# Row maxima one block further ahead, key loads split up, GpSimd selects on the diagonal, and the closing layer norm inside the layer loop

## The chip, the cores and the metric

The kernel runs on one core of a Trainium2 chip. The metric is the device time of one launch in microseconds. Before the change three timed runs gave 2288.20, 2286.68 and 2292.41 us (median 2288.2). The profile is of one further execution, which took 2297.92 us; its span, from the first to the last instruction, is 2294.1 us.

## What is computed

The input x has 2048 rows of 128 numbers. A first block adds to x the layer norm of a causal attention with 16 heads of 8 dimensions; a second adds to that the layer norm of six layers, each a windowed attention (16 heads of 64, windows of 32 keys) and a gated feed-forward net. Cut to what the change touches:

```python
def _L0_attn_ref(x, w_attn, w_proj):                 # first block
    qkv = jnp.einsum('btc,oc->bto', x, w_attn)
    ...                                              # 16 heads of DK = 8
    attn = jnp.einsum('bhqd,bhkd->bhqk', q, k) * DK ** (-0.5)
    mask = jnp.triu(jnp.ones((t, t), dtype=bool), k=1)
    attn = jnp.where(mask, -jnp.inf, attn)           # later keys count nothing
    attn = jax.nn.softmax(attn, axis=-1)
    out = jnp.einsum('bhqk,bhkd->bhqd', attn, v)
    ...
    return jnp.einsum('btc,oc->bto', out, w_proj)

x = L0_attn_x
x = x + _layernorm(_L0_attn_ref(_layernorm(x, axis=-1), ...), axis=-1)
x = x + _layernorm(_L0_ffn_ref(_layernorm(x, axis=-1), ...), axis=-1)   # six layers in _L0_ffn_ref
return x
```

## The kernel before

The program has four stages, each a block of its own with a barrier and a clearing of semaphores behind it: the causal attention (to about 536 us of the span), a short stage that turns its heads back, projects and normalises (to about 576 us), the six layers (to about 2276 us), and a last stage with the closing layer norm.

**The causal attention.** The 2048 queries are four chunks of 512. A *block* is one chunk and four heads, so there are 16 blocks; blocks 0 to 3 are chunk 0, 4 to 7 chunk 1, and so on. Block b has `steps_of(b)` = 4, 8, 12 or 16 steps, one for each 128 keys up to the end of its chunk; its last four steps are on the diagonal. Each step does three things: `scores_kq` (L599) multiplies keys by queries for the four heads into two pairs of PSUM banks, `st`, keys on partitions; ScalarE takes the exponential of each pair into `probs` (L524), two instructions a step; `values` (L617) multiplies the probabilities by the values into `o`. TensorE runs the values of a step behind the scores of the next one.

The softmax subtracts a row's maximum, and that maximum must be there before the exponential. So each block also has *units*: `scores_qk` (L573) computes the scores the other way round, queries on partitions, for 128 queries of one head against up to 512 keys, into one of three banks `sc`, and VectorE reduces the unit to its maximum (`maxima`, L449). Blocks of chunk 0 to 3 have 16, 32, 48 and 64 units, 640 in all; a unit on the diagonal has 128 to 512 keys and one mask product more (L589). When a block's units are done, VectorE reduces them once more (`row_max`), TensorE turns the result (`turn_max`, L593), ScalarE copies it (`copy_max`), GpSimd splits it into three bf16 parts (`split_max`, L405 to L416), and SyncE writes these by DMA into three more rows of the block's queries (`place_max`, L352), where the product with three rows of ones subtracts them. `scores_kq` of a block's first step waits for that (`m_placed`).

Later keys are masked by a second product: on a diagonal step `scores_kq` adds `ident_bf` times `mask_kq`, 128 columns wide, to each head's scores (L612), 16 blocks x 4 steps x 4 heads = 256 of them.

**The order of the work.** TensorE's order is written out by the planner `lay_out` (L258): 26 units are put in front of block 0 (`FIRST`), the turn of block 0's maxima behind the first 20 of them (`FIRST_TURN`); after that it walks over blocks, steps and five places of a step (ahead of each head's `scores_kq`, and ahead of `values`), and puts units in as long as a bank is free by its own costs, at most to three blocks ahead, and all that are due. A turn goes in at the latest at the end of step 2 of the block before. ScalarE follows the same table; GpSimd splits the blocks' maxima one after the other.

**The queues.** All DMAs of this stage are issued by SyncE, in the order of L358 to L380. The split queries and keys go out to DRAM (`store_queries`, `store_keys`) and come back with the parts arranged for the products (`load_queries` for a block, `load_keys` for a chunk, three DMAs of 384 KB). The keys of chunk 0 are loaded whole ahead of the first unit, those of chunk 1 ahead of `place_max(0)`, those of chunks 2 and 3 behind `place_max(1)`.

**The six layers** run in slots over tiles of 128 rows; the feed-forward net of a chunk runs two chunks behind, and writes the stream `Y` with `add_ffn` (L1173). In the drain behind the last tile the engines have less and less to do: the net of the last chunk ends alone. Only then does the last stage begin: TensorE turns `Y` back (L1545), VectorE takes statistics, GpSimd a power, VectorE normalises (L149) and adds (L1559) for four groups of 512 rows, and SyncE stores each group (L1573).

## Time and profile before

| | us |
|---|---|
| median of three timed runs | 2288.2 (2286.68 to 2292.41) |
| the profiled execution | 2297.92 |
| its span | 2294.1 |
| TensorE busy | 2142.2 (93%) |
| VectorE busy | 1943.0 (85%) |
| ScalarE busy | 1773.8 (77%) |
| GpSimd busy | 1152.2 (50%) |

The shares are means over stages with different limits. In rows of slices each digit is the busy share of one fortieth of the span (57.35 us) in tenths; the clock row gives the clock that TensorE was granted, in tenths of 2.4 GHz. In rows of groups and of the timeline, the brackets give the idle time of the engine ahead of an instruction and what ended it. TensorE's loads of weights (PEld) overlap its products (PE).

### The profile page before, as it was taken

Reading aid. Unit: us, or ns where it says so; the run is one execution under the profiler, and the core shown is the slowest. Engines: PE = TensorE matmul, PEld = TensorE weight load, DVE = VectorE, ACT = ScalarE, POOL = GpSimd, SP = SyncE. Lnnn points to the kernel's source line nnn. Section 1 sums busy time; section 2 is a strip of 40 time slices with the busy share of each in tenths; the row PEclk is TensorE's granted clock in tenths of the full one; section 3 lists DMA queues with packets and bytes.
Section 4 is the critical chain, followed back from the end, with each engine's and each line's share of the span. In section 5 each row is a group of like instructions: output and inputs, shape, how many; then the busy total and the mean of one; then the engine's idle time right before and its main releaser. Section 6 shows DMA issues by size and latency. Waiting matters only on the chain. (4 is left out here: it accounts for less than half of the span.)

```text
span 2294.1 us, 54326 instructions
## 1 busy us (share of the span) xinstructions
PE 2142.2 (93%) x21396; PEld 1312.6 (57%) x21396; DVE 1943.0 (85%) x2696; ACT 1773.8 (77%) x2166; POOL 1152.2 (50%) x507
## 2 busy tenths in 40 slices
PE   5899999996699999999999999999999999999994
PEld 2333333323276666666666666666666666766662
DVE  6588899904599999989998999989999899999983
ACT  2345556694488899899898899889999899899872
POOL 1000000002476676766766766756766666767640
PEclk7689999998799999999999999999999999999998
DMA  5200000003011111111211111111111111211110
GB/s 144 54 16 12 12 6 12 1 1 90 10 44 33 29 57 47 48 29 29 65 39 39 38 38 47 47 39 29 56 41 36 41 36 47 57 35 36 35 29 28
DMA packets 54860, 88.07 MB, mean 38 GB/s; under 512 B 16265, under 2 KB 37575, under 8 KB 54599
## 3 DMA queue, kind: packets, MB, share of 16 engines
q1 hardware_dynamic: 54599, 84.46, 13.3%
q8 instruction: 180, 2.95, 0.5%
q14 instruction: 81, 0.66, 0.1%
HBM read 29.51 MB, written 4.19 MB: 15 GB/s over the span
## 5 line engine op out<-in xcount | busy, mean ns | idle before, releaser
L969 POOL TENSOR_TENSOR prod_s<-qk_n,tab 128x1024 f32<-128x1024 f32 x192 | 450.6, 2369 | 506.1 <-DVE qk_n L1104 506.1
L1371 PE MATMUL pj<-wqkv_sb,xs 128*128 128x512 f32 x1152 | 574.4, 622 | 15.8 <-ACT xs L1227 10.4
L1053 POOL TENSOR_TENSOR rnorm<-ssum,minus_half 128x32 f32<-128x32 f32 x96 | 521.4, 5431 | 20.3 <-DVE ssum L1098 20.1
L524 ACT ACTIVATE probs<-st 128x1024 f32<-128x1024 f32 (+3 forms) x320 | 272.3, 895 | 207.6 <-PE st L612 105.9
L453 DVE TENSOR_REDUCE mpart<-sc 128x1 f32<-128x512 f32 (+3 forms) x640 | 347.6, 604 | 79.0 <-PE sc L589 49.4
L1371 PEld LDWEIGHTS pj<-wqkv_sb,xs 128*128 128x128 f32 x1152 | 198.6, 192 | 181.8 <-issue 156.0
L1118 DVE TENSOR_TENSOR prod_c<-prod_c,prod_s 128x1024 f32<-128x1024 f32 x192 | 234.9, 1224 | 5.6 <-POOL prod_s L969 2.3
L1111 DVE TENSOR_TENSOR prod_c<-qk_n,tab 128x1024 f32<-128x1024 f32 x192 | 234.6, 1222 | 3.3
L1092 DVE TENSOR_REDUCE ssum<-squares 128x16 f32<-128x1024 f32 x192 | 224.7, 1212 | 10.4 <-ACT squares L1238 10.4
L1380 PEld LDWEIGHTS tb<-ident,prod_c 128*128 128x128 f32 x1536 | 177.0, 141 | 88.5 <-issue 78.7
L410 POOL CAST nm<-negm 16x128 bf16<-16x128 f32 x16 | 4.5, 281 | 433.5 <-ACT negm L503 433.5
L586 PE MATMUL sc<-k_rows,q_rows 72*128 72x512 bf16 (+3 forms) x640 | 207.6, 376 | 14.0 <-DMA q_rows<-q_parts 5.4
L1238 ACT ACTIVATE squares<-pj 128x1024 f32<-128x1024 f32 x192 | 197.0, 1026 | 29.4 <-PE pj L1371 27.1
L1380 PE MATMUL tb<-ident,prod_c 128*128 128x128 f32 x1536 | 201.2, 274 | 19.2 <-ACT qbd L1252 17.0
L1399 PEld LDWEIGHTS sb<-kt,qbd 128*64 128x64 f32 x6144 | 192.4, 138 | 41.1 <-issue 41.1
L1425 PEld LDWEIGHTS ub<-ptbd,v_odd 128*64 128x64 f32 x3072 | 157.5, 138 | 87.4 <-issue 83.6
L1399 PE MATMUL sb<-kt,qbd 128*64 128x64 f32 x6144 | 205.7, 225 | 0.0
L607 PE MATMUL st<-q_rows,k_rows 75*128 75x512 bf16 (+3 forms) x640 | 188.3, 362 | 18.1 <-DMA q_rows<-nm 15.7
L1425 PE MATMUL ub<-ptbd,v_odd 128*64 128x64 f32 x3072 | 190.9, 226 | 14.4 <-issue 7.3
L1252 ACT ACTIVATE qbd<-tb 64x1024 f32<-64x1024 f32 x192 | 194.9, 1015 | 9.3 <-PE tb L1380 8.2
L1279 ACT ACTIVATE ptbd<-ub 64x1024 f32<-64x1024 f32 x192 | 195.3, 1017 | 2.5 <-PE ub L1410 1.3
L1433 PE MATMUL ub<-ot,wo_sb 128*128 128x128 f32 x1536 | 187.3, 275 | 2.5 <-ACT ot L1286 2.5
(134 smaller groups left out, 3800.0 us busy)
## 6 DMA issues: line engine op xcount, KB each, us to landing
v_odd<-v_even SPq DMA_DIRECT2D x96, 384.0 KB, 3.5
v_odd<-v_even SPq DMA_DIRECT2D x96, 128.0 KB, 3.4
wqkv_sb<-in_L_ffn_Wqkv_dram SPq DMA_DIRECT2D x18, 512.0 KB, 3.7
q_rows<-q_parts SPq DMA_DIRECT2D x48, 96.0 KB
k_rows<-k_parts SPq DMA_DIRECT2D x12, 384.0 KB
wo_sb<-in_L_ffn_Wo_dram SPq DMA_DIRECT2D x6, 512.0 KB, 4.0
rot<-const_rot_dram SPq DMA_DIRECT2D x1, 2048.0 KB, 10.7
w_sb<-in_L_ffn_W_dram SPq DMA_DIRECT2D x6, 341.0 KB
```

Of the source, the lines that this page charges most:

```text
L453: v.tensor_reduce(mpart[b % 2][:, 4 * hh + ii, kc:kc + 1], sc_bank[unit_slot[k] % SC][:, 0:width(ii, kc, chunk_of(b))], AX.X, ALU.max).the ...
L524: a.activation(probs[n % 2][:, 2 * r:2 * r + 2, off:BANK], st_bank[r][:, :, off:BANK], ACT.Exp, scale=float(DK) ** -0.5).then_inc(exp_done ...
L586: mm = pe.matmul(bank[:, 0:n], q[0:QROWS, hh, ii * P:(ii + 1) * P], k_rows[0:QROWS, kc, h, 0:n], start=True, stop=not last, skip_group_che ...
L969: eng.tensor_tensor(dst[:, :, ::-1, :], src, table.broadcast_to([P, HEADS, 2, DIM_HEAD // 2]), ALU.mult).then_inc(sin_done[p], 1)
L1053: g.tensor_tensor(rnorm[:].rearrange("p k h -> p (k h)"), ssum[:].rearrange("p k h -> p (k h)"), minus_half[:, 0:2 * HEADS], ALU.pow).then ...
L1092: v.tensor_reduce(ssum[:, p, :], squares[p][:], AX.X, ALU.add).then_inc(summed[p], 1)
L1111: v.tensor_tensor(prod_c[p][:], qk_n[p][:], tab[s][:, 2 * p, :].unsqueeze(1).broadcast_to([P, HEADS, DIM_HEAD]), ALU.mult).then_inc(cos_do ...
L1118: v.tensor_tensor(prod_c[p][:], prod_c[p][:], prod_s[p][:], ALU.add).then_inc(added[p], 1)
L1371: last = pe.matmul(pj[:, r * BANK:(r + 1) * BANK], xs[s][:], wqkv_sb[:, cols], start=True, stop=True)
L1380: last = pe.transpose(tb[:, a * P:(a + 1) * P], prod_c[p][:].rearrange("p h d -> p (h d)")[:, a * P:(a + 1) * P], ident[:])
L1399: last = pe.matmul(sb_[64 * g:64 * g + 64, col:col + 2 * WINDOW], qbd[:, pair, win, :, :].rearrange("p h q -> p (h q)"), kt[s][:, pair, wi ...
L1425: last = pe.matmul(dst, vals[:, col:col + DIM_HEAD], ptbd[:, pair, g, :, h * WINDOW:(h + 1) * WINDOW], start=True, stop=True, skip_group_c ...
```

## The change

- The planner puts 32 units in front of block 0 instead of 26. It counts the time that `place_max` takes (`PLACING`), lets units fill it, and puts a turn in as soon as the block's maxima are made, ahead of further units, instead of late. Followed through its own integer arithmetic it places the turns of blocks 1 to 15 in step 0 or 1 of the block before, where they stood at the end of step 2 (but for the last). When blocks 4, 8 and 12 begin, 109, 272 and 517 units stand ahead in TensorE's order, instead of 107, 268 and 510. The last unit stands in step 8 of block 13 instead of step 9.
- The keys of chunk 0 are loaded by four heads (`load_first_keys`), each quarter behind the block's queries. `place_max(0)` is issued ahead of the queries of block 3 and of the keys of chunk 1; the keys of chunks 2 and 3 are issued in the loop, at blocks 4 and 6.
- The 256 mask products of `scores_kq` go. Instead GpSimd sets the probabilities of later keys to zero after the exponential (`keep_earlier`): on each of the 64 diagonal steps two selects of 128 partitions x 2 heads x 128 columns, f32, in place. `values` waits for them on those steps. They stand in GpSimd's queue with `split_max`, in the order of steps.
- The last stage goes, with its barrier. Its work stands in the drain of the six layers, behind slots: groups 0 and 1 in the third slot of the first drain chunk, group 2 in the fourth, group 3 in the fourth slot of the second, right behind the last `add_ffn`. The turns use the banks `pj` and `tb`.

```diff
-            FIRST, FIRST_TURN = 26, 20
+            FIRST, FIRST_TURN = 32, 20
+
+            PLACING = 28 * BANK
...
+                for n, (kind, which) in enumerate(users):
+                    if n >= SC:
+                        now = max(now, freed[-SC] + 200)
+                    if kind == "turn":
+                        now += 300
+                        freed.append(now + 2000)
+                        placed = {0: now + PLACING}
+                        continue
...
+                            begins = placed[b] if j == 0 and place == 0 else now
                             while k < len(ALL_UNITS):
                                 of, u = ALL_UNITS[k]
-                                due = of <= b or (of == b + 1 and j >= (1 if chunk_of(b) == 0 else 2))
+                                due = of <= b or (of == b + 1 and j >= 1)
...
-                                if not due and (held or free > now + 100):
+                                waiting = turn in made and turn <= b + 1 and max(now, begins) > made[turn] + 700
+                                if waiting or (not due and (held or free > max(now + 100, begins - 700))):
                                     break
...
-                                if late or (now > made[turn] + 700 and now > freed[-SC] + 200):
+                                if late or max(now, begins) > made[turn] + 700:
                                     now = max(now, freed[-SC] + 200, made[turn] + 500) + 300
                                     freed.append(now + 2000)
+                                    placed[turn] = now + PLACING
...
+                    def load_first_keys(quad):
+                        sp.wait_ge(parts_stored[1], 16)
+                        heads = slice(QUAD * quad, QUAD * (quad + 1))
+                        for b in range(PARTS):
+                            sp.dma_start(k_rows[b * PARTS * DK:(b + 1) * PARTS * DK, 0, heads, :],
+                                         k_parts[0, heads, :, :, :].rearrange("h d a t -> (d a) h t")
+                                         ).then_inc(first_keys[quad], 16)
...
                     load_queries(0)
-                    load_keys(0)
+                    load_first_keys(0)
                     store_queries(1)
                     store_keys(1)
                     load_queries(1)
+                    load_first_keys(1)
                     store_queries(2)
                     store_keys(2)
                     load_queries(2)
-                    load_queries(3)
+                    load_first_keys(2)
                     store_queries(3)
                     store_keys(3)
+                    place_max(0)
+                    load_queries(3)
+                    load_first_keys(3)
                     load_keys(1)
-                    place_max(0)
-                    place_max(1)
-                    load_keys(2)
-                    load_keys(3)
                     for b in range(BLOCKS):
-                        if 1 <= b and b + 1 < BLOCKS:
+                        if b + 1 < BLOCKS:
                             place_max(b + 1)
                         if b + QSLOTS < BLOCKS:
                             load_queries(b + QSLOTS)
+                        if b in (4, 6):
+                            load_keys(b // 2)
...
+                    def keep_earlier(b, j, r):
+
+                        off = skipped(b, j)
+                        g.wait_ge(exp_done[r], steps_before(b) + j + 1)
+                        rows = probs[(steps_before(b) + j) % 2][:, 2 * r:2 * r + 2, off:off + P]
+                        g.affine_select(out=rows, in_=rows, compare_op=ALU.is_ge, fill=0.0, base=0,
+                                        pattern=[[0, 2], [1, P]], channel_multiplier=-1).then_inc(diag_kept[r], 1)
+
+                    split_max(0)
                     for b in range(BLOCKS):
-                        split_max(b)
+                        for j in range(steps_of(b)):
+                            if j >= 4 * chunk_of(b):
+                                for r in range(2):
+                                    keep_earlier(b, j, r)
+                            for place in range(5):
+                                if (b, j, place) in turn_places:
+                                    split_max(turn_places[b, j, place])
...
-                        diag = j >= 4 * c
                         mm = pe.matmul(st_bank[r][:, e, off:BANK],
                                        k_rows[0:QROWS + PARTS, j // 4, heads_of(b)[hh], j % 4 * P:(j % 4 + 1) * P],
-                                       q[0:QROWS + PARTS, hh, off:BANK], start=True, stop=not diag,
-                                       skip_group_check=True)
-                        if diag:
-                            mm = pe.matmul(st_bank[r][:, e, off:off + P], ident_bf[:], mask_kq[:], start=False,
-                                           stop=True, skip_group_check=True)
+                                       q[0:QROWS + PARTS, hh, off:BANK], start=True, stop=True)
...
                         for r in range(2):
-                            pe.wait_ge(exp_done[r], n + 1)
+                            if j >= 4 * chunk_of(b):
+                                pe.wait_ge(diag_kept[r], 4 * b + j - 4 * chunk_of(b) + 1)
+                            else:
+                                pe.wait_ge(exp_done[r], n + 1)
...
+            def outputs_at(l, c, k):
+
+                if isinstance(l, int) and l == DEPTH:
+                    return {(0, 2): (0, 1), (0, 3): (2,), (1, 3): (3,)}.get((c, k), ())
+                return ()
...
+                    def out_stats(m):
+                        v.wait_ge(l_full, m + 1)
+                        stats3(v, m, tiles_of(out_bank[m]))
+
+                    def out_rows(m):
+                        apply3(v, m, yrow_tiles(m), tiles_of(out_bank[m])).then_inc(normed3, 1)
+                        v.wait_ge(normed3, m + 1)
+                        rows = slice(4 * m, 4 * m + 4)
+                        v.tensor_tensor(xin[:, rows, :], xin[:, rows, :], yrow[:, rows, :], ALU.add).then_inc(out_made, 1)
...
+                    def turn_out(m):
+                        pe.wait_ge(y_made, chunk_done(LAST_CHUNKS + m))
+                        pe.wait_ge(*((v_made, done(LAST_TILE)) if m < 2 else (turn_taken[1], done(LAST_TILE))))
+                        for k in range(4):
+                            t = 4 * m + k
+                            last = pe.transpose(out_bank[m][:, k * P:(k + 1) * P], Y[:, 1 + t * P:1 + (t + 1) * P], ident[:])
+                        last.then_inc(l_full, 1)
```

## Rows read from the trace of the kernel before

**Rows 1.** The page's slices: VectorE's busy tenths and TensorE's granted clock.
```profile
DVE  6588899904599999989998999989999899999983
PEclk7689999998799999999999999999999999999998
```

**Rows 2.** Busy time by stretches: stretch, length, each engine's busy us (instructions), granted clock, DMA.
```profile
34.20:56.00 21.80, 11.42 (x53) 5.14 (x53) 11.47 (x27) 0.27 (x1) 1.40 (x4) 0.50 0.70 166
56.00:117.30 61.30, 50.79 (x314) 22.62 (x315) 31.57 (x65) 20.23 (x32) 4.19 (x12) 0.69 0.27 54
117.30:132.30 15.00, 12.13 (x93) 4.95 (x92) 12.84 (x25) 6.08 (x11) 1.40 (x4) 0.99 0.05 17
132.30:235.00 102.70, 101.00 (x682) 36.93 (x679) 88.12 (x167) 55.37 (x74) 5.59 (x16) 0.92 0.05 14
235.00:383.70 148.70, 146.60 (x964) 48.31 (x965) 134.20 (x248) 86.03 (x106) 5.59 (x16) 0.98 0.03 10
383.70:459.40 75.70, 75.02 (x473) 22.75 (x472) 71.37 (x128) 46.21 (x54) 2.80 (x8) 1.00 0.01 1
459.40:535.70 76.30, 73.78 (x521) 17.47 (x513) 0.04 (x1) 68.04 (x82) 1.40 (x4) 1.00 0.01 1
```

**Rows 3.** Waits of TensorE from 55 to 135 us: total, times, longest.
```profile
PE st L607 <- DMA q_rows<-nm: 15.7, 4, 9.4
PE sc L586 <- DMA q_rows<-q_parts: 5.4, 1, 5.4
```

**Rows 4.** Timeline around the first units and the first block: start, us, engine, line.
```profile
26.57 3.85 PE L561 MATMUL st<-w_t,xn_t 128*128 128x128 f32 x32
...
34.25 0.26 PE L586 MATMUL sc<-k_rows,q_rows 72*128 72x128 bf16 x1 [3.82 <-DMA k_rows<-k_parts]
...
44.05 0.27 ACT L503 ACTIVATE negm<-sc 16x128 f32<-16x128 f32 x1 [13.00 <-PE sc L596]
...
46.03 26.71 SPq L355 DMA_DIRECT2D q_rows<-nm  x6
...
56.05 0.59 PE L607 MATMUL st<-q_rows,k_rows 75*128 75x512 bf16 x1 [9.38 <-DMA q_rows<-nm]
```

**Rows 5.** The placing of the maxima, from the view of its tile (all blocks).
```profile
DMA to landing us min/median/max: 1.6/1.7/8.6
```

**Rows 6.** Timeline: a mask product and the product behind it.
```profile
469.99 0.22 PE L612 MATMUL st<-mask_kq,ident_bf 128*128 128x128 bf16 x1
...
470.05 0.22 PE L607 MATMUL st<-q_rows,k_rows 75*128 75x128 bf16 x1
```

**Rows 7.** Groups of GpSimd's instructions to 600 us: busy, mean ns, idle before.
```profile
L401 POOL MEMSET v_ext<- 128x2304 f32 x1 | 2.0, 2023 | 0.0
...
L397 POOL TENSOR_SCALAR_AFFINE_SELECT mask_kq<-mask_kq 128x128 bf16<-128x128 bf16 x1 | 0.3, 294 | 0.0
```

**Rows 8.** Timeline, two diagonal steps: the exponentials, and the values made from them.
```profile
339.69 1.51 ACT L524 ACTIVATE probs<-st 128x768 f32<-128x768 f32 x2 [1.87 <-PE st L612]
...
343.14 0.83 PE L625 MATMUL o<-probs,v_ext 128*9 128x384 f32 x8
...
531.12 1.51 ACT L524 ACTIVATE probs<-st 128x768 f32<-128x768 f32 x2 [0.28 <-PE st L612]
...
533.22 0.83 PE L625 MATMUL o<-probs,v_ext 128*9 128x384 f32 x8
```

**Rows 9.** Timeline of the end.
```profile
2265.59 0.75 DVE L1169 SCALAR_TENSOR_TENSOR hid<-sb,b_col,gate 114x512 f32<-114x512 f32 x1 [7.44 <-PE sb L1458]
...
2275.20 0.75 DVE L1176 SCALAR_TENSOR_TENSOR Y<-sb,b_col,Z 128x512 f32<-128x512 f32 x1 [3.11 <-PE sb L1466]
...
2279.22 1.01 POOL L143 TENSOR_TENSOR ln_rstd<-ln_rstd,minus_half 128x4 f32<-128x4 f32 x1 [21.27 <-DVE ln_rstd L137]
```

**Rows 10.** The chain of waits that ended last: its first product and its last normalising.
```profile
2276.96 0.65 PE fbank L1545 x4
...
2289.37 1.29 DVE yrow L149 x4
```

More of the change, by code:

```diff
@@ L216, in sandwich_kernel @@
             ones_placed = sem1("ones_placed")
-            k_loaded = [sem1(f"k_loaded{c}") for c in range(NCH)]
+            k_loaded = {c: sem1(f"k_loaded{c}") for c in range(1, NCH)}
+            first_keys = [sem1(f"first_keys{q}") for q in range(QUADS)]
             q_loaded = [sem1(f"q_loaded{s}") for s in range(QSLOTS)]
@@ L223, in sandwich_kernel @@
             st_full, exp_done = [sem1(f"st_full{r}") for r in range(2)], [sem1(f"exp_done{r}") for r in range(2)]
+            diag_kept = [sem1(f"diag_kept{r}") for r in range(2)]
             pv_done, o_free = sem1("pv_done"), sem1("o_free")
@@ L264, in lay_out @@
                 users += [("unit", k) for k in range(FIRST_TURN, FIRST)]
-                now, reader, freed, k, turn, made, ends = 0, 0, [0] * len(users), FIRST, 1, {0: 0}, {}
+                now, reader, freed, k, turn, made, ends = 0, 0, [], FIRST, 1, {}, {}
+                for n, (kind, which) in enumerate(users):
[6 more added lines that the diff above has]
+                        continue
+                    of, u = ALL_UNITS[which]
+                    hh, ii, kc = units_of(of)[u]
+                    w = width(ii, kc, chunk_of(of))
+                    now += w + P
+                    reader = max(reader, now + 480) + 5 * w // 2 + 144
+                    freed.append(reader)
+                    if u == len(units_of(of)) - 1:
+                        reader += 500
+                        made[of] = reader
                 for b in range(BLOCKS):
@@ L298, in lay_out @@
                                     turn += 1
+                            now = max(now, begins)
                             now += cols + diag if place < 4 else 4 * cols + 480
@@ L858, in sandwich_kernel @@
             f_bank = [sb_[:, r * BANK:(r + 1) * BANK] for r in range(2)]
+            out_bank = [bank[:, r * BANK:(r + 1) * BANK] for bank in (pj, tb) for r in range(2)]
             def per(name, count):
@@ L1030, in _ @@
                     run_slots(sp, chunk)
+                    for n in range(NT // 4):
+                        sp.wait_ge(out_made, n + 1)
+                        rows = slice(4 * n, 4 * n + 4)
+                        sp.dma_start(out[:, n * BANK:(n + 1) * BANK, :].rearrange("a (n p) c -> p (a n) c", p=P),
+                                     xin[:, rows, :]).then_inc(stored, 16)
+                    sp.wait_ge(stored, 16 * (NT // 4))
                     for q, count in ((consts_loaded, CONSTS), *((q, DEPTH) for q in w_loaded),
```

63 lines of the change are left out of this document (17 added, 46 removed).

## The prediction

> **What bounds the kernel now.** I read the slices first, then busy time by stretches, then the waits, then the timeline at the places that these pointed to. The slices [rows 1] are to show that the six layers (slices 10 to 39) run at an even pace which the change doesn't touch, and that slices 0 to 3 are the weak ones: VectorE at 5 to 8 tenths, the clock at 6 to 8. The stretches [rows 2] divide the attention. From 34 to 56 us VectorE makes the first maxima for 11.5 us and then everything stands. From 56 to 132 (blocks 0 to 3) VectorE is busy 44.4 of 76.3 us at a mean clock of 0.69 and then 0.99. From 132 to 459 it is busy 86%, 90% and 94%: the maxima are the bound, with TensorE close behind. From 459 on no maxima are left, VectorE is done, and ScalarE's exponentials fill 68 of 76 us. So the attention ends when the maxima end, plus some 76 us; whatever lets VectorE start earlier, or idle less, moves the end. The waits [rows 3] name what stops the first blocks: the placing of maxima by DMA (15.7 us, 9.4 of them ahead of block 0) and one load of queries (5.4 us). The timeline [rows 4] shows the first unit waiting for keys until 34.25, though the value products end at 26.57 + 3.85 = 30.4, and block 0 starting only at 56.05.
>
> **The change part by part**, against the profiled execution (2297.92 us, 9.7 above the median of 2288.2).
>
> *Front.* A quarter of the keys is waited for instead of all, so the first unit can follow the value products: 34.25 becomes about 30.7 (3.6 us; bounds 0 and 3.8). Twenty units and the turn take 44.05 - 34.25 = 9.8 us as before, splitting 46.03 - 44.05 = 2.0, the three issues about 1.8 [rows 4]: the last placing is issued near 43.5. A placing lands in 1.7 us by the median and 8.6 at the most [rows 5]; the 8.6 is the one that now stands behind the keys of chunk 1, and the change puts it ahead of them. So 45.2, or 52.1 if stores ahead of it hold it as long. Meanwhile the 12 further units take 12 x 0.49 = 5.9 us, until 46.2. Block 0 starts near 46.5 instead of 56.05: **-9.5** (bounds -4 and -10), with six units more behind it. On SyncE the placing now waits ahead of the queries of block 3 and the keys of chunk 1; nobody needs these until block 0 is under way.
>
> *Blocks 0 to 3.* 76.3 us [rows 2]. The waits behind the first (15.7 - 9.4) + 5.4 = 11.7 us [rows 3] should go, as turns stand in step 0 or 1 and the keys of chunks 2 and 3, which kept the queries waiting, come later. Of the mask products a quarter (64) lies here; one costs 470.05 - 469.99 = 0.06 us of TensorE at full clock [rows 6], twice that at half, 4 to 8 us. Left: 57 to 61; with 77 units to place instead of 81, 54 to 58. That is the upper end, with the clock as it is. The lower is VectorE's: 44.4 x 77 / 81 = 42.2 us busy, at the 90% of the stretch from 235, 47. Idle spaces, after which the clock stood at 0.5, go, but the first stretch, with units alone, ran at 0.50, and there are now 32 of them. I take 55, nearer the row as it is: **-21**. In these steps the GpSimd selects have room: all sixteen are on the diagonal, but here exponentials and values are far apart.
>
> *Blocks 4 to 7.* 102.7 us, VectorE 88.1 [rows 2]; 163 units instead of 161 (+1.1); 64 x 0.06 = 3.8 us of TensorE go. The planner still puts one burst of units (17, before 15) into block 4, where the clock's dip lies now, so most of that stays. **-5** (bounds +1 and -10).
>
> *Blocks 8 to 11.* 245 units instead of 242 (+1.7); 3.8 us of TensorE go, which VectorE's 10% of idle time can use in part: **-1** (+2 to -5). *To the last unit:* 123 instead of 130, 75.7 x 7 / 130 = 4.1, and a little of 16 mask products: **-4.5** (-3 to -6).
>
> *Tail.* The last unit stands a step earlier, so 39.5 steps are left instead of 38.5: 76.3 / 38.5 = +2.0. On its 12 diagonal steps mask products of 4 x 0.06 go and the selects come. Price of a select: the trace has 0.29 us for 128 columns and 0.88 ns a column (2.02 us / 2304) in a plain fill [rows 7]; 256 columns are 0.29 to 0.59, and I take 0.41, nearest to the fill's slope; two in a queue behind two exponentials end about 0.6 after the second. In the middle the values start 1.94 us after the exponential's end (343.14 - 341.20) and the select hides; in the tail 0.59 (533.22 - 532.63), so it just fits or costs up to 0.35 a step [rows 8]. I take -0.5 for both: **+1.5** (-1 to +6).
>
> *Selects and splits in one queue.* A split behind a select waits for that step's exponential, some 2 to 3 us; since turns stand early in the block before, this is hidden by the rest of that block (4 steps in chunk 0, more later). If a block of chunk 0 took under 9 us, it would show as a wait.
>
> *The end.* Y is complete at 2275.95 and the span ends at 2294.1: 18.1 us [rows 9]. Left behind the last `add_ffn` is one group: 0.1 + the turn 0.65, statistics until GpSimd starts 2279.22 - 2277.61 = 1.6, its power 1.0 and 0.1 on either side together, and from the last normalising to the end of the span 2294.1 - 2289.37 = 4.7 with the store [rows 9, 10]: 8.2 us. **-9.9** (bounds -8 and -10). Groups 0 to 2 (some 3.6 us of VectorE each) lie beside the last net, where VectorE has waits like the 7.44 us [rows 9]; were all of them exposed, 10.8 us would be lost and nothing gained. I see no step there that they delay by more than 1 us.
>
> Sum: -9.5 - 21 - 5 - 1 - 4.5 + 1.5 - 9.9 = -49.4. 2297.9 becomes 2248.5, and the median 2288.2 becomes **2239**. A part at the middle of its bounds and not at the end nearest to its row would differ by some 5 us.
>
> **The rivals.**
>
> *The clock stays up.* Once the waits are gone TensorE has no idle space of several us in blocks 0 to 3, and the clock, at 0.99 in the stretch from 117 and 1.00 from 383 [rows 2], could hold from block 1 on. Then blocks 0 to 3 are bound by VectorE, 47 us (-29), blocks 4 to 7 by -9, 8 to 11 by -4: -65, 2223. Against it: bursts of units remain, with 0.50 in the first stretch.
>
> *The clock stays down.* The other way: with fewer products, no mask fillers and more bursts, TensorE stays at half its clock through blocks 0 to 3. For it speaks the 0.50 with VectorE busy in half the stretch [rows 2]; against it that block 3 already runs at 0.99. The four blocks have 20,480 columns of scores, 20,480 of values (four passes: 384 columns are 0.64 us at 2.4 GHz, and the step takes 0.83 [rows 8]) and 36,400 in 77 units: 77,400, 64 us at 1.2 GHz, 68 with the little that lies between: -8 there, -2 in blocks 4 to 7: -32, 2256.
> The Trainium skill, page "TensorE: Matmul & The Clock Gate", section "A second HAM failure mode: psum-queue depth-cycling", says that going round PSUM banks leaves TensorE small idle spaces between groups, in which its clock swings. The 0.50 of the stretch with nothing but units on three banks agrees with it [rows 2], and by that rule this rival's 2256 would be the time.
>
> *The DMA waits come back elsewhere.* The keys of chunk 1 now stand ahead of `place_max(1)`, those of chunk 2 ahead of `place_max(6)`. If each placing behind keys takes 8.6 us [rows 5] and the front's does too, the front gives 4 and blocks 0 to 3 only some 4: -24, 2264. Against it: placings have a block's length to land in.
> The Trainium skill, page "DMA: Bandwidth & Descriptors", section "Queues, rings and completion order", says that each engine takes the descriptors of a ring in order, and that a DMA's semaphore counts only when the earlier writes are done. The 8.6 us placing behind the keys agrees [rows 5]; by that rule alone the placing of block 1 would land near 62 us, about when block 1 can start.
>
> *The select is dear.* One mechanism on the other side: TensorE stands in order at `values` until both selects are done, on 64 steps. If from exponential to values takes L, it loses about 36 (L - 1.9) + 12 (L - 0.6) + 16 (L - 3) us. It eats the 49 us at L = 2.7 (173 - 124 = 49), a select of 1.2 us, three times my price. At L = 3 it is 68 lost, +19: 2307. Against it: 0.29 us for half the size [rows 7].
>
> **How the numbers follow.** Forecast 0.48 (its own range 2229 to 2248), clock up 0.18, clock down 0.21, DMA waits 0.07, select dear 0.04, and 0.02 that a mixture ends within 7 us of before. The range takes in the clock cases and the bounds of the front: 2220 to 2264. A measurement of this kernel can tell about 0.3% (7 us) from no change. The end alone gives more than that, so faster has 0.92; same 0.04 and slower 0.04 hold the dear select and what I don't see.
>
> **What would show it.** Right: the first unit near 31 us, block 0 near 46, no wait for placed maxima over 2 us, block 4 near 102 us, the last maximum near 419, the attention's end near 496, the span's end 8 to 9 us behind the last Y. Wrong: a granted clock near 0.5 through blocks 0 to 3; values waiting for selects before the tail; an idle ScalarE at the start of blocks; selects over 0.6 us; the last net starting later than now. If the attention ends within 20 us of before, my reading of the first blocks is wrong.

## The result, and the profile after

The kernel after takes **2235.7 us** (median of 4 runs, 2233.41 to 2238.35), the kernel before beside it 2288.6 (4 runs): ratio 0.9767, 95% interval 0.975 to 0.9784. Forecast were 2239 and a range of 2220 to 2264. The profiled execution took 2234.95 us with a span of 2233.2, so span against span the change is -60.9 us, median against median -52.9; the difference is taken up below.

| stage | before, us | after, us | difference | forecast |
|---|---|---|---|---|
| first unit at | 34.25 | 30.26 | | 30.7 |
| block 0 starts at | 56.05 | 44.90 | -11.15 | -9.5 (-4 to -10) |
| blocks 0 to 3 | 76.3 | 50.0 | -26.2 | -21 |
| blocks 4 to 7 | 102.6 | 100.0 | -2.6 | -5 |
| blocks 8 to 11 | 148.7 | 145.8 | -2.9 | -1 |
| on to the last maximum | 75.6 | 71.4 | -4.2 | -4.5 |
| tail, to the attention's last output copy | 76.5 | 78.7 | +2.2 | +1.5 |
| layers, to the last Y complete | 1740.3 | 1734.2 | -6.1 | 0 |
| last Y to the span's end | 18.1 | 8.2 | -9.9 | -9.9 |

Blocks end here at the start of the copy of their last outputs; the last maximum is taken at its start. Outside the span the time fell too: an execution's time exceeds its span by 3.8 to 4.4 us in every execution of the kernels with the closing stage, and by 1.7 to 2.0 us in every execution of those with the closing norm in the drain, also of the one that changes nothing else. These 2 us stand in no row of the table.

The page's slices after, VectorE's busy tenths and the granted clock, answer to [rows 1]:

```profile
DVE  8889999305999999999998999989999899999984
PEclk8899999996999999999999999999999999999998
```

Slices 0 and 1 have filled up (65 became 88), and the weak stretch at the attention's end begins a slice earlier (the 3 in slice 7). The stretches, in the columns of [rows 2]:

```profile
30.00:44.90 14.90, 12.47 (x73) 5.65 (x73) 13.86 (x34) 1.03 (x3) 1.39 (x4) 0.73 0.65 178
44.90:94.93 50.03, 47.82 (x330) 18.21 (x329) 41.25 (x86) 26.12 (x41) 18.11 (x48) 0.88 0.28 59
94.93:194.90 99.97, 98.34 (x625) 31.82 (x624) 89.19 (x170) 55.43 (x73) 18.47 (x48) 0.93 0.18 36
194.90:340.72 145.82, 144.19 (x899) 43.47 (x896) 135.39 (x248) 86.69 (x107) 19.80 (x52) 0.98 0.03 9
340.72:412.30 71.58, 71.17 (x440) 20.95 (x439) 68.10 (x123) 44.29 (x51) 4.58 (x12) 1.00 0.01 3
412.30:491.40 79.10, 74.03 (x485) 14.57 (x477) 0.00 (x0) 70.44 (x84) 11.02 (x28) 1.00 0.00 1
```

VectorE is now busy 41.25 of 50.03 us in blocks 0 to 3, where it was 44.41 of 76.3: its work is some units less, its idle time is 8.8 us instead of 31.9. The granted clock there is 0.88, where it was 0.69 and then 0.99; the rival of a clock that stays up had 1.00. Where VectorE's waits went, TensorE's waits from 44 to 135 us show (total, times, longest), beside [rows 3]:

```profile
PE st L654 <- DMA q_rows<-nm: 1.1, 1, 1.1
PE sc L634 <- DVE mpart L499: 0.9, 5, 0.2
```

15.7 us of waiting for placed maxima became 1.1, and 5.4 for queries became nothing. The front, beside [rows 4]:

```profile
30.26 0.22 PE L634 MATMUL sc<-k_rows,q_rows 72*128 72x128 bf16 x1
...
38.64 0.27 ACT L549 ACTIVATE negm<-sc 16x128 f32<-16x128 f32 x1 [7.58 <-PE sc L644]
...
40.62 1.84 SPq L387 DMA_DIRECT2D q_rows<-nm  x3
...
44.90 0.63 PE L654 MATMUL st<-q_rows,k_rows 75*128 75x512 bf16 x1
```

The twenty units and the turn now take 38.64 - 30.26 = 8.4 us; they took 9.8. Block 0 starts with no wait in its bracket: the twelve further units filled the placing. The select, in the groups of lines to 540 us:

```profile
L454 POOL TENSOR_SCALAR_AFFINE_SELECT probs<-probs 128x256 f32<-128x256 f32 x128 | 51.4, 407 | 340.8 <-ACT probs L570 339.3
```

0.407 us, where 0.41 had been taken between 0.29 and 0.59 [rows 7]. And the end, beside [rows 9]:

```profile
2224.24 0.75 DVE L1252 SCALAR_TENSOR_TENSOR Y<-sb,b_col,Z 128x512 f32<-128x512 f32 x1 [3.11 <-PE sb L1554]
...
2227.33 1.01 POOL L142 TENSOR_TENSOR ln_rstd<-ln_rstd,minus_half 128x4 f32<-128x4 f32 x1 [17.75 <-DVE ln_rstd L136]
...
2230.49 0.37 SPq L1092 DMA_DIRECT2D out_dram<-xin  x1
```

One group stands behind the last Y, and the span ends at 2233.2.

### The profile page after: what moved, and what is told of

Read it like the earlier page. It is cut to its first block and busy times, and to the rows that moved or that the text cites. A ratio compares the mean times of both kernels' runs of the same rounds, so it can differ in the third digit from the quotient of the medians.

```text
span 2233.2 us, 53917 instructions
## 1 busy us (share of the span) xinstructions
PE 2118.0 (95%) x21140; PEld 1289.3 (58%) x21140; DVE 1939.0 (87%) x2696; ACT 1773.7 (79%) x2166; POOL 1202.1 (54%) x633
## 5 line engine op out<-in xcount | busy, mean ns | idle before, releaser
L1451 PE MATMUL pj<-wqkv_sb,xs 128*128 128x512 f32 x1152 | 572.8, 620 | 16.2 <-ACT xs L1307 10.8
L454 POOL TENSOR_SCALAR_AFFINE_SELECT probs<-probs 128x256 f32<-128x256 f32 x128 | 51.4, 407 | 340.8 <-ACT probs L570 339.3
L1505 PE MATMUL ub<-ptbd,v_even 128*64 128x64 f32 x3072 | 185.4, 222 | 4.6 <-issue 4.6
```

The costliest lines, as they stand in the source:

```text
L1451: last = pe.matmul(pj[:, r * BANK:(r + 1) * BANK], xs[s][:], wqkv_sb[:, cols], start=True, stop=True)
L1505: last = pe.matmul(dst, vals[:, col:col + DIM_HEAD], ptbd[:, pair, g, :, h * WINDOW:(h + 1) * WINDOW], start=True, stop=True, skip_group_c ...
```

## The experiments

Each time has the kernel before on the same chip beside it; a ratio is to that. Stages are read from each run's own profile.

### The end alone

```diff
--- before
+++ e1_end: the closing norm in the drain, and nothing else of the change
+            out_bank = [bank[:, r * BANK:(r + 1) * BANK] for bank in (pj, tb) for r in range(2)]
...
+                            for m in outputs_at(l, c, k):
+                                out_stats(m)
+                            for m in outputs_at(l, c, k):
+                                out_rows(m)
...
-        with ExitStack() as ctx:
-            banks = [ps(f"fbank{g}", [P, BANK]) for g in range(NT // 4)]
```

> The kernel before with the closing layer norm moved into the drain, and nothing else. My theory: only the last group's 8.2 us stay behind the last Y where 18.1 stood, and groups 0 to 2 are hidden beside the last net: 9.9 us less than before, about 2278.5, attention unchanged at 536 us. Rival: the three early groups delay the last net (its first feature product later against Z of the last tile) by 3.6 us or more each: 2282 to 2289.

Measured: 2280.16 us, ratio 0.994 (0.9915 to 0.9965). Last Y complete at 2268.58, span's end 2276.8: 8.2 us, as in the kernel after. Where groups 0 to 2 went, VectorE's waits of the last net show. Before, from 2150 us on:

```profile
DVE hid L1169 <- PE sb L1458: 13.9, 5, 7.4
DVE Y L1176 <- PE sb L1466: 10.4, 3, 7.1
```

and with the closing norm in the drain:

```profile
DVE hid L1189 <- PE sb L1492: 9.2, 5, 2.7
DVE Y L1206 <- PE sb L1508: 3.3, 2, 3.1
```

24.3 us of waiting became 12.5: the 11.8 us hold the three groups of 3.6 us, 10.8. So the end is worth its 9.9 us of the span, alone and in the whole, and 2 us outside it (together a ratio of 0.9948, inside the interval), and the rival of exposed groups falls.

### Mask products back, selects out

```diff
--- after
+++ e2_masks
-                            if j >= 4 * chunk_of(b):
-                                for r in range(2):
-                                    keep_earlier(b, j, r)
...
+                        if j >= 4 * c:
+                            mm = pe.matmul(st_bank[r][:, e, off:off + P], ident_bf[:], mask_kq[:], start=False,
+                                           stop=True, skip_group_check=True)
```

> The changed kernel with the 256 mask products back and no selects. My theory: the mask products are worth little, 4 to 8 us in blocks 0 to 3 and some 4 us after, and the selects cost nothing but some 0.5 to 2 us in the tail: 5 to 9 us more than the changed kernel, 2241 to 2245. Rival, the products are what freed TensorE: 15 us or more back, over 2250. Rival, the selects cost as much as they save: within 3 us of the changed kernel, 2233 to 2239.

Measured: 2240.07 us, ratio 0.9774 (0.9744 to 0.9804), which can't be told from after by the time alone. The attention ends 3.3 us later (last output copy 494.12 against 490.80), or 1.6 us later than in a second execution of the kernel after (492.55, below): less than the 5 to 9 us expected, about what the rival of selects that cost what they save allowed. Two of its stretches:

```profile
45.40:96.40 51.00, 50.44 (x398) 23.91 (x396) 42.08 (x88) 26.05 (x42) 5.57 (x16) 0.88 0.25 57
...
415.70:494.70 79.00, 75.83 (x533) 17.85 (x525) 0.00 (x0) 70.50 (x84) 1.39 (x4) 1.00 0.01 1
```

In blocks 0 to 3 the 64 mask products cost nothing that can be told (51.0 us, against 50.0 and 51.6 in the two executions of after), not the 4 to 8 of the sum. In the tail they cost nothing (79.0 against 79.1): TensorE works 1.8 us less without them, but ScalarE's 70.5 us of exponentials and copies bound it. What is left lies in blocks 8 to 11 (146.8 against 145.8) and between.

### Selects alone

```diff
--- before
+++ e9_selonly: keep_earlier in GpSimd's queue and the wait in values, the mask products out
-                        if diag:
-                            mm = pe.matmul(st_bank[r][:, e, off:off + P], ident_bf[:], mask_kq[:], start=False,
-                                           stop=True, skip_group_check=True)
...
+                            if j >= 4 * chunk_of(b):
+                                pe.wait_ge(diag_kept[r], 4 * b + j - 4 * chunk_of(b) + 1)
```

> The kernel before, with the selects in place of the 256 mask products and nothing else of the change. Putting the mask products back into the kernel after moved the attention's end by 3.3 us. Theory (TensorE's time on the diagonal is worth what it is in the kernel after): the attention ends 3 to 5 us ahead of 535.7 us, ratio 0.998. Rival (in the kernel before TensorE runs the first blocks at half clock, so a mask product costs twice, as the prediction had it): 8 to 12 us ahead, ratio 0.996. Second rival (the stalls there hide them): within 1.5 us, ratio 1.00.

Measured: 2288.11 us, ratio 0.9975 (0.9961 to 0.9988), 6 us; the attention's last output copy starts at 530.70 instead of 535.69, 5.0 us earlier. That is the upper end of the first theory. Of these 5.0 none lie in blocks 0 to 3 (76.8 us against 76.3). TensorE's waits in these first blocks are the ones of [rows 3], a little longer:

```profile
PE st L622 <- DMA q_rows<-nm: 17.0, 4, 9.9
PE sc L602 <- DMA q_rows<-q_parts: 5.7, 1, 5.7
```

In the first blocks TensorE waits for DMAs with the mask products and without them, which fits that their time there comes free. 4.1 us lie in blocks 8 to 11 (144.6 against 148.7), and there the granted clock is 1.00 instead of 0.98: before, TensorE ran from 241.6 to 249.0 us at 0.57. Whether the products brought that stretch about was not tried, so their own price there is not shown. By both runs the selects are worth some 2 to 5 us, and nothing that shows in the first blocks.

### SyncE's order of before

```diff
--- after
+++ e3_queue
-                    load_first_keys(0)
+                    load_keys(0)
...
-                    place_max(0)
-                    load_queries(3)
-                    load_first_keys(3)
                     load_keys(1)
+                    place_max(0)
+                    place_max(1)
+                    load_keys(2)
+                    load_keys(3)
```

> The changed kernel with SyncE's order of before: the keys of chunk 0 whole, those of chunk 1 ahead of place_max(0), those of chunks 2 and 3 behind place_max(1). My theory: the order of the queue gave the front its 11 us and took away the 5.4 us for queries; both come back, and the placing of block 0 lands near 55 us: block 0 starts at 53 to 56 instead of 44.9, 12 to 20 us more, 2248 to 2256. Rival, the planner's 32 units and early turns did it: they fill the wait, and the time stays within 5 us, 2231 to 2241.

Measured: 2261.07 us, ratio 0.9856 (0.9829 to 0.9883): 24 us behind after by the attention's end (514.70), where 12 to 20 were expected. First unit 33.64, block 0 at 54.98, block 4 at 120.1. Its waits from 44 to 135 us, and its blocks 0 to 3:

```profile
PE sc L621 <- DMA q_rows<-q_parts: 7.8, 1, 7.8
PE st L641 <- DMA q_rows<-nm: 5.8, 2, 5.1
```

```profile
54.98:120.10 65.12, 55.97 (x332) 21.07 (x332) 42.04 (x84) 26.11 (x41) 18.09 (x48) 0.72 0.26 55
```

The front gives back 10.1 us and blocks 0 to 3 another 15.1 (65.1 against 50.0), with 8.5 us of wait in them (of the 13.6, 5.1 lie ahead of block 0). VectorE's work is the same 42 us. What is left of the 15.1, 6.6 us, goes with the clock: 0.72 instead of 0.88.

### The planner of before

```diff
--- after
+++ e4_plan
-            FIRST, FIRST_TURN = 32, 20
-
-            PLACING = 28 * BANK
+            FIRST, FIRST_TURN = 26, 20
...
-                                if late or max(now, begins) > made[turn] + 700:
+                                if late or (now > made[turn] + 700 and now > freed[-SC] + 200):
```

> The changed kernel with the planner of before (26 units in front, turns at the end of step 2), queue and selects as changed. My theory: waits for placed maxima come back at blocks 1 to 4 (3.4, 1.4 and 2.2 us before), with the idle clock behind them; 26 units fill the front less by 3 us: 10 to 18 us more, 2246 to 2254. Rival, the queue alone did it: within 4 us of the changed kernel, 2232 to 2240.

Measured: 2262.35 us, ratio 0.9868 (0.9843 to 0.9894): 22 us behind after by the attention's end (512.85), where 10 to 18 were expected. Block 0 starts even earlier than after (43.83), but then:

```profile
PE st L631 <- DMA q_rows<-nm: 9.4, 5, 3.3
```

```profile
43.83:115.60 71.77, 63.02 (x339) 22.97 (x340) 43.93 (x88) 26.49 (x41) 18.33 (x48) 0.67 0.20 43
```

There are five waits of 9.4 us in all, 2.5 of them ahead of block 0, the clock is 0.67, and blocks 0 to 3 take 71.8 us. That is 21.8 more than in after, of which 6.9 are waits and 2.7 VectorE's for units that stood ahead of block 0 there (43.93 against 41.25); the 12 us left go with the clock. Undone one at a time, queue order 23.9, planner 22.0 and masks 3.3 sum to 49.2, near the attention's 44.9: order and planner are worth about the same. Leaving out VectorE's 2.7, the time lost in blocks 0 to 3 is 1.8 times its waits with the queue's order and 2.8 times with the planner, at a clock that fell. The planner also sets where the bursts of units stand, so how much of the second is the price of the waits is not shown.

### Selects two, three and six times

```diff
--- after
+++ e10_sel2 (SELECTS = 2), e6_sel3 (3), e7_sel6 (6)
+SELECTS = 3
...
+                        for again in range(SELECTS):
+                            if again:
+                                g.wait_ge(diag_kept[r], SELECTS * (4 * b + j - 4 * chunk_of(b)) + again)
                             g.affine_select(out=rows, in_=rows, compare_op=ALU.is_ge, fill=0.0, base=0,
```

> As after, each select issued twice. With one, the last select ends 0.47 us behind the second exponential by the median, and the values start 0.62 behind it in the tail, 1.9 in the middle; with three, 2.2 to 2.6 us behind it, and the values 0.15 after that everywhere. Theory (a select is free until the room of its step is used up): with two the last ends some 1.3 us behind, so the middle hides it and the tail's 12 steps pay 0.85 each: +10 us (8 to 13), attention's end near 501, about 2247, ratio 0.981. Rival (any lengthening costs in the middle too, as three cost by their median of +62): +25 us or more, 2262, ratio 0.987.

> As after, but each of the 128 selects is issued three times in a row (the second and third change nothing of the result). One took 0.41 us; the three of the first half begin at the end of the first exponential, about 0.9 us ahead of the second one's end, and the three of the second half follow, so the values start about 1.6 us behind the second exponential instead of 0.6. Theory (the selects lie in the gap that the middle of the attention has anyway, 1.9 us, and only the tail's steps pay): +12 us in the tail, 12 steps by 1.0, and under 3 us ahead of it; about 2248, ratio 0.983. Rival (TensorE waits for every select, also in the middle): 64 steps by 1.0, +60 us, about 2300, ratio 1.00.

> As after, but each select issued six times: the values start about 4.5 us behind the second exponential. Theory, by the prediction's formula 36(L - 1.9) + 12(L - 0.6) + 16(L - 3) with L = 4.5: 94 + 47 + 24 = 165 us more, slower than the kernel before: about 2400, ratio 1.05. Rival (in the middle a long select lets TensorE make units instead, so that the maxima run ahead and the loss is made up later; only the tail pays): +47 to +70, about 2295, ratio 1.00.

Measured, with the time L from the end of a step's second exponential to its values (the median over diagonal steps by the trace; middle: blocks 4 to 11, tail: blocks 13 to 15):

| selects | L in the middle, us | L in the tail, us | attention's last copy | median | ratio |
|---|---|---|---|---|---|
| 1 (after) | 1.8 | 0.62 | 490.8 | 2236.8 | 0.976 (0.9731 to 0.9789) |
| 2 | 1.8 | 1.40 | 505.7 | 2250.6 | 0.9795 (0.9773 to 0.9817) |
| 3 | 2.4 | 2.76 | 527.3 | 2299.1 | 1.0012 (0.9972 to 1.0052) |
| 6 | 6.9 | 8.0 | 730.0 | 2474.6 | 1.0802 (1.0768 to 1.0836) |

The first row's median and ratio are of the kernel after run once more, on the chip of three and six selects; its 490.8 is of the first profile:

> The kernel after itself, beside the next three on one chip. Both theories: as before, 0.977 of the kernel before (0.975 to 0.979). The layers from the attention's last output copy to the last Y took 1734 us in its first profile and 1740 in that of the kernel before, though nothing of them was changed but their end: if that is the state of the chip in that one execution and not the change, this profile may show anything from 1733 to 1740 there; if the change had made the layers faster, it shows 1734 again.

In this second profile the layers took 1734.6 us, blocks 0 to 3 51.6, and the attention's last copy started at 492.55, so that the same kernel differs by 1.7 us there from one execution to another. That the layers are quick here too would go with a change that made them so; the run with the selects alone decides that below.

With one select the last one ends 0.47 us behind the exponential, and in the tail the values start 0.62 behind it, about as they did without selects (0.59, [rows 8]): it just fits. TensorE's waits in the tail of after (412.4 to 491 us) are small:

```profile
PE o L671 <- POOL probs L454: 1.2, 4, 0.4
```

They are at the last two steps of a block, whose exponentials are short. With two selects the attention ends 14.9 us later (13.1 against the second execution of after), where 8 to 13 were expected, and the loss isn't in the tail alone. Two stretches of that kernel, blocks 4 to 7 and the tail:

```profile
96.40:201.70 105.30, 103.24 (x625) 32.67 (x624) 89.72 (x170) 55.63 (x73) 31.07 (x80) 0.89 0.18 35
...
422.60:506.30 83.70, 74.07 (x485) 14.67 (x477) 0.00 (x0) 70.44 (x84) 20.31 (x52) 1.00 0.01 1
```

The tail pays 5 us, less than the 10 of 12 steps by 0.85. Blocks 4 to 7 pay another 5, at a clock of 0.89 instead of 0.93, though L is unchanged there, and blocks 8 to 11 3 us (148.9). This profile is of a long execution: of the five runs two took 2243.5 us at a mean clock of 0.974, and three, this one among them, 2250.6 to 2253.3 at 0.970 to 0.971. So two selects cost some 7 to 15 us. With three selects the tail itself loses clock; its waits from 432 us on and its stretch:

```profile
PE o L675 <- POOL probs L458: 10.8, 10, 1.6
```

```profile
431.90:527.90 96.00, 82.99 (x485) 15.65 (x477) 0.00 (x1) 70.45 (x84) 29.72 (x76) 0.86 0.00 1
```

10.8 us of wait make the tail 17 us longer, at 0.86 instead of 1.00. The theory of +12 us falls, and the rival (+60) had the median: its ten runs lie in two groups, 2275 to 2280 and 2298 to 2308 us, and the profiled one is of the lower group, so that +36.5 us in its attention stand against +62 in the median. The runs of the upper group have the lower mean clock (0.949 to 0.959, against 0.963 to 0.967); where it falls was not profiled. By the prediction's formula L = 2.4 and 2.76 give 36 x 0.5 + 12 x 2.16 = 44 us (its third term is nothing below L = 3), and its point of no gain was L = 2.7: by the median three selects are about that point (ratio 1.0012). Six are beyond it, as expected in sign, but not in size: L was 6.9 to 8.0 and not 4.5, and for these the formula gives 36 x 5.0 + 12 x 7.4 + 16 x 4.5 = 341 us, against 239 measured. The formula has no term for the other work that TensorE could do meanwhile; whether that makes the difference was not tried.

### Products that keep TensorE busy, and the keys of chunk 1 in quarters

In the kernel after the clock falls to half in the front and again around the start of block 4. Three stretches, in the columns of [rows 2]:

```profile
37.30:54.40 17.10, 16.50 (x75) 7.37 (x76) 13.06 (x31) 4.21 (x6) 4.32 (x12) 0.51 0.64 139
54.40:91.90 37.50, 35.29 (x273) 13.03 (x271) 33.61 (x68) 20.24 (x34) 15.19 (x40) 1.00 0.15 37
91.90:109.00 17.10, 16.60 (x67) 5.84 (x66) 12.15 (x25) 4.74 (x7) 1.39 (x4) 0.51 0.05 16
```

The front's fall stands in the timeline of the units, here two with the same product ahead of it and behind it:

```profile
35.60 0.34 PE L634 MATMUL sc<-k_rows,q_rows 72*128 72x384 bf16 x1 [0.26 <-DVE mpart L499]
...
37.25 0.50 PE L634 MATMUL sc<-k_rows,q_rows 72*128 72x384 bf16 x1 [0.26 <-DVE mpart L499]
```

```diff
--- after
+++ e8_fill: after each of the 32 front units
+                    def fill(k):
+                        of, u = ALL_UNITS[k]
+                        hh, ii, _ = units_of(of)[u]
+                        pe.matmul(st_bank[0][:, 0, :], q_rows[of][0:QROWS, hh, ii * P:(ii + 1) * P],
+                                  k_rows[0:QROWS, 0, heads_of(of)[hh], :], start=True, stop=True)
+
+                    pe.wait_ge(r1_made, NQK)
...
```

> As after, with one more product of the same queries and keys behind each of the 32 units ahead of block 0, into a bank that is not yet in use; nothing reads it. In after the granted clock falls to half at 37 us, while TensorE waits for VectorE between units, and stays there until 54 us. Theory (the clock follows the idle space between units): full clock from 17 us on into block 0, blocks 0 to 3 take 46 to 48 us instead of 50.0, and the time falls by 2 to 4 us: 2232, ratio 0.9755. Rival (VectorE bounds blocks 0 to 3 whatever the clock): blocks 0 to 3 as before within 1 us, and the time within 1 us or longer.

Measured: 2238.48 us, ratio 0.977 (0.9739 to 0.98): no change in the time, as the rival had it, but not for its reason. Its first stretches and the start of block 1:

```profile
30.20:56.70 26.50, 24.34 (x186) 12.12 (x184) 23.18 (x58) 6.63 (x12) 5.87 (x16) 0.99 0.68 162
56.70:70.30 13.60, 11.30 (x51) 4.55 (x52) 6.05 (x13) 4.16 (x5) 2.98 (x8) 0.51 0.08 24
```

```profile
54.62 0.28 PE L644 MATMUL sc<-ident,mrow 128*16 128x128 f32 x1
59.00 0.61 PE L654 MATMUL st<-q_rows,k_rows 75*128 75x512 bf16 x1 [4.11 <-DMA q_rows<-nm]
```

The clock does hold, until 56.7 us. But TensorE, at block 1 by 54.9 us, meets the placing of block 1, issued at 49.99 and landed only before 59.0: ahead of it in the queue stand the keys of chunk 1 (issued at 46.26). The wait takes the gain, and the clock falls with it: blocks 0 to 3 take 54.3 us, 4.3 longer than in after, and 2.4 us of that come back in blocks 8 to 11 (143.4). So the next two kernels:

```diff
--- after
+++ e11_quads (and e12_fillquads, on top of e8_fill)
-                    load_keys(1)
                     for b in range(BLOCKS):
                         if b + 1 < BLOCKS:
                             place_max(b + 1)
+                        if b < QUADS:
+                            load_second_keys(b)
```

> As after, but the keys of chunk 1 come in four quarters, each behind the placing of the next block's maxima, instead of all at once ahead of the placing of block 1. Theory (in after that load, 44 to 61 us, delays nothing, since at half clock block 1 starts only at 58.9): block 1 starts within 1 us of 58.9 and the time is the same within 2 us, ratio 0.9765. Rival (the load holds the placing of block 1 already there): block 1 starts 2 us or more earlier and blocks 0 to 3 take 47 or less instead of 50 to 51.6.

> Both: the extra products behind the 32 front units, which held the clock at full until 56.4 us in their own run but only brought TensorE sooner to a wait of 4.1 us for the placing of block 1 (issued behind the keys of chunk 1), after which the clock fell; and the keys of chunk 1 in quarters behind the placings. Theory: that wait is gone, block 1 starts near 55 instead of 58.9, the clock stays full, blocks 0 to 3 take 44 to 47 us (50.0 in after), and the time falls by 3 to 6 us: near 2233, ratio 0.9745. Rival (VectorE, busy 41 of the 50 us, and the next placings take it back): block 4 starts within 2 us of 95, no change.

Quarters alone: 2235.95 us, ratio 0.9743 (0.9725 to 0.976). Block 1 starts at 59.4 (58.9 in after), blocks 0 to 3 take 49.1: theory right, no gain, since at half clock block 1 isn't ready before the placing. Both: **2223.8 us**, ratio 0.9689 (0.9672 to 0.9707), faster than either kernel and twice the gain expected. The profiled execution is the shortest of its five, 2218.47 us. Its stretches to block 7, and the start of block 1:

```profile
30.30:88.40 58.10, 54.84 (x414) 23.12 (x413) 52.92 (x116) 24.85 (x41) 19.43 (x52) 1.00 0.32 90
88.40:105.40 17.00, 16.43 (x67) 5.71 (x65) 11.47 (x24) 4.73 (x6) 1.39 (x4) 0.51 0.06 18
105.40:192.20 86.80, 85.61 (x576) 27.37 (x575) 79.29 (x149) 52.61 (x68) 17.05 (x44) 1.00 0.20 42
```

```profile
54.69 0.28 PE L656 MATMUL sc<-ident,mrow 128*16 128x128 f32 x1
54.80 0.38 PE L666 MATMUL st<-q_rows,k_rows 75*128 75x512 bf16 x1
```

Block 1 starts at 54.8 with no wait, and the clock holds for 58 us, to 88.4. Blocks 0 to 3 take 47.3 us, at the upper edge of the expected 44 to 47, and end at 91.8 instead of 94.9. The attention's last copy starts at 485.8, 5.0 us ahead of after (6.8 ahead of its second execution) and 7.5 ahead of the quarters alone; the medians of the last two kernels differ by 12.2. The rest lies in the layers (below), which neither edit touches.

The front's clock agrees with a rule of the Trainium skill, page "TensorE: Matmul & The Clock Gate", section "A second HAM failure mode: psum-queue depth-cycling": TensorE that cycles through banks has small idle spaces in which its clock swings. With units alone it fell here to 0.51, with a product in each gap it stayed at 0.99. The wait for block 1's placing agrees with another rule of the Trainium skill, page "DMA: Bandwidth & Descriptors", section "Queues, rings and completion order", by which an engine takes a ring's descriptors in order: behind the keys the placing held TensorE 4.11 us, ahead of them not at all.

## Why the prediction was right or wrong

**The front: right in its steps, too small in one.** The first unit came 0.4 us ahead of the forecast, the splitting took 40.62 - 38.64 = 1.98 us (2.0 taken), block 0 started at 44.9 instead of 46.5. The gain of 11.15 us lies outside the stated bound of 10. The step that failed is "twenty units and the turn take 9.8 us as before": they take 8.4. In the kernel before they ran after an idle space of 3.82 us at half clock [rows 2, 4]; now they follow the value products, and the clock is full until 37.3 us. With SyncE's order of before a wait of 3.17 us for keys stands ahead of them again, and they take 43.45 - 33.64 = 9.8 us, at a clock of 0.50 (0.90 in after).

**Blocks 0 to 3: right in cause, under-sized.** 50.0 us against 55, inside the stated 47 to 58. Two terms were off, in opposite directions. The mask products were taken at 4 to 8 us and are worth nothing that shows (51.0 with them, 50.0 and 51.6 without). The waits were counted at their own 11.7 us; but undone one at a time queue order and planner bring 15.1 us and 21.8 us of these blocks back, with 8.5 and some 7 us of wait, and a clock of 0.72 and 0.67 instead of 0.88. A wait here costs itself and goes with a stretch at half clock, and I kept "the clock as it is" for the upper end. Choosing 55, near that end, made the miss.

**Blocks 4 to 7, 8 to 11.** -2.6 and -2.9 instead of -5 and -1, both inside their bounds. That most of block 4's dip would stay was right: the clock is 0.51 from 91.9 to 109 us.

**To the last unit, and the tail: right.** -4.2 for -4.5; +2.2 for +1.5. The +2.0 for one step more is what there is; the -0.5 for masks and selects was nothing (79.0 us with mask products, 79.1 with selects).

**The select: right.** 0.407 us for 0.41; hidden in the middle, just fitting in the tail. The rival of a dear select was about right as to its point: at three times the price the gain is gone by the median, though four of the ten runs keep 13 to 18 us of it. Its arithmetic had a slip: at L = 2.7 it took the third term as -5 us; with that term at nothing the point is L = 2.6.

**The end: right for the span**, -9.9 us, by the run that changes it alone as well. That the stage's going also takes 2 us outside the span was not in the sum.

**What the sum left out.** The layers took 6 us less in the profile of after. That is not the change: the kernel with the selects alone, whose layers and end are those of before, has 1735.4 us there, and the others with the new end, all but the last one, 1733.5 to 1739.3. The layers differ by up to 6 us from one execution to another, and the profiled one of before was slow there, by some 5 of the 9.7 us that it stood above its median. Against the medians (-52.9 us) the forecast of -49 is therefore nearer than against the spans (-60.9). That nearness is partly luck: the parts measured give more, 43 to 45 us in the attention (39.5 forecast), 9.9 at the end and 2 outside the span, 55 to 57 in all, and beside the kernel before on another chip the kernel after is 56.1 us faster by the medians.

**The rivals.** The clock went a third way: full in 54.4 to 91.9 us, half in 37.3 to 54.4 and 91.9 to 109. "The clock stays up" had 2223, and the kernel that keeps it up to 88.4 us takes 2223.8, but it runs on at half clock from 88.4 to 105.4 us, and part of its gain lies in the layers, so that the two numbers meet partly by chance. "The DMA waits come back elsewhere" (its terms add up to -27, not the -24 written, unless 3 us at block 6 were meant) didn't happen in after, where half clock hid it: the placing of block 1 was as late as the rival feared, and showed the moment TensorE was faster.

## What to carry to other kernels

Price a wait of TensorE as the wait plus the half-clock stretch that goes with it; here the two were 1.8 and up to 2.8 times the wait. A removed wait can uncover a transfer that lower speed had covered: read when each late transfer lands against when it would be needed if the engine ran at its full clock. And before a step is put between exponential and values, read the shortest gap between these two, not the mean one: a select of 0.41 us fitted a gap of 0.6, two cost some 7 to 15 us.

## What the runs showed of the hardware

In the front the granted clock fell to 0.51 while TensorE had gaps of 0.16 to 0.27 us between units; with products that nobody reads in these gaps it stayed at 0.99 to 56.7 us. Each gap alone is too short to stand out among the waits.

The layers, the same code in all these kernels but for their end, stop TensorE for "issue" (no cause that the profile shows) at four places, some 275 us apart. Its waits for issue from 575 to 2225 us in after:

```profile
PE ub L1505 <- issue: 7.6, 7, 1.4
```

In the kernel before, from 620 to 2270 us, the total is about the same; but at two of the four places the clock fell too, as the stretches below it show:

```profile
PE ub L1425 <- issue: 7.3, 5, 1.7
```

```profile
1521.60:1528.40 6.80, 6.71 (x37) 4.42 (x37) 0.67 (x4) 2.05 (x2) 1.03 (x1) 0.53 0.02 4
1798.00:1801.40 3.40, 3.36 (x25) 2.28 (x25) 0.16 (x1) 1.02 (x1) 1.82 (x1) 0.55 0.04 11
```

In the profiled execution of the kernel with products and quarters there is no stop for issue in the layers at all, and they take 1722.4 us instead of 1734.2; that execution lies 5.3 us below its median. What sets these stops was not tried; the kernels differ in what stands ahead of the layers, not in the layers, and why this one has none stays open. So of its 12 us the 5 to 7.5 in the attention are what the runs trace to the edit, and the rest only goes with it.
